# Layer 2's keys, values and energy gate computed inside layer 1's recurrence, and a reordered start of the dense experts

## The diff under test

In a1, layer 2's values (8 pieces of two sequences), the energy gate (7 small DVE operations and one turning), its spreading (8 pieces) and the gated keys (8 pieces) are done in single steps of the recurrence, at the step numbers listed in `VALUES_AT` to `KEYS_AT`, in the PSUM banks of a1's inputs and gates. PE does a piece in the step itself in place of `keep_up(3)`, DVE or ACT takes it out in the next step. Layer 2's weights, bias and energies are loaded at a1's start into SBUF that f0 used; keys and values are kept in `g.rows` and `g.r` until a2. The block a2 then has only the norm and the queries ahead of its loop. In the dense experts, the first product of the second chunk is issued on PE ahead of the gates' turning, and DVE's first split of the hidden values stands ahead of its copy of the turned gates; PE's program of the expert loop has its first pass written out. a3 keeps its own keys and values and shares the two buffers.

```diff
-def over_experts_loop(eng, n_experts, body):
+def over_experts_loop(eng, n_experts, body, opening=None):
 
     if n_experts > 2:
-        with eng.Fori(0, n_experts // 2 - 1) as ep:
+        if opening:
+            opening(0, False)
+        with eng.Fori(1 if opening else 0, n_experts // 2 - 1) as ep:
             body(ep, False)
         body(n_experts // 2 - 1, True)
     else:
-        body(0, True)
+        (opening or body)(0, True)
...
-    def body(ep, last):
+    def body(ep, last, raised=0):
         steps = steps_of(ep, n_experts)
         for step in steps:
-            if not (last and step == steps[-1]):
+            if not (last and step == steps[-1]) and not (raised and step == steps[0]):
                 up(*next_step(*step))
             down(*step)
             _, i, c = step
             widen_tensor(pe, g, r, ep * 2 + (i + first_gate), c, r.sem[f"copied{c % 2}"], turn(*step))
 
+    def opening(ep, last):
+        body(ep, last, raised=1)
+
     up(0, 0, 0)
+    up(0, 0, 1)
     turn_gates_tensor(pe, g, r)
-    over_experts_loop(pe, n_experts, body)
+    over_experts_loop(pe, n_experts, body, opening)
...
     router_vector(dve, g, r, kind, where)
+    split_lo(0, 0, 0)
     turn_gates_vector(dve, g, r)
-    split_lo(0, 0, 0)
     over_experts_loop(dve, n_experts, body)
...
+        e.wide, e.keys, e.values = ret, g.rows, g.r
...
+        VALUES_AT, ENERGY_AT, TURN_ENERGY_AT = (18, 20, 24, 28, 30, 50, 52, 56), (54, 61, 62, 63, 66, 68, 70), 60
+        SPREAD_AT, KEYS_AT = (82, 84, 88, 92, 94, 97, 99, 101), (103, 105, 107, 109, 111, 113, 115, 117)
...
+        def aside(j):
+            return bank(g, IN_BANK if j % 2 else GATE_BANK)[:, 0:2 * S]
+
+        def piece(t, at):
+            return at.index(t) if t in at else None
...
+            sp.dma_start(g.a2_w[:, :], w["a2_w"]).then_inc(e.sem["w"], 16)
+            sp.dma_start(g.a2_bias[:, :], w["a2_bias"]).then_inc(e.sem["bias"], 16)
+            sp.dma_start(e.bv[:, :], w["a2_bv"].partition_broadcast(128)).then_inc(e.sem["bv"], 16)
+            sp.dma_start(e.raw[:, :].rearrange("p (b f) -> p b f", b=B), w["energy"].rearrange("b s f -> s b f")).then_inc(e.sem["raw"], 16)
...
+            def values_out(j):
+                dve.wait_ge(e.sem["v_mm"], j + 1)
+                out = e.values[:, j * 2 * HEADS * VW:(j + 1) * 2 * HEADS * VW].rearrange("p (t h c) -> p t h c", h=HEADS, c=VW)[:, :, :, 0:DH]
+                dve.tensor_tensor(out, aside(j).rearrange("p (t h c) -> p t h c", h=HEADS, c=DH),
+                                  e.bv[:, :].rearrange("p (h c) -> p h c", c=DH).unsqueeze(1).to_broadcast([128, 2, HEADS, DH]),
+                                  ALU.add).then_inc(e.sem["v_out"], 1)
+
+            def keys_out(j):
+                dve.wait_ge(e.sem["k_mm"], j + 1)
+                dve.wait_ge(e.sem["wide"], j + 1)
+                dve.scalar_tensor_tensor(out=pair_of_tiles(e.keys, j), in0=aside(j), scalar=g.a2_bias[:, 1:2],
+                                         in1=pair_of_tiles(e.wide, j), op0=ALU.add, op1=ALU.mult).then_inc(e.sem["k_out"], 1)
+
+            def energy(i):
...
+                if i == 6:
+                    dve.wait_ge(es["step"], 5)
+                    dve.tensor_scalar(e.gate[:, :], e.cols[:, :], 0.9, 0.1, ALU.mult, ALU.add).then_inc(es["gate"], 1)
...
+                if t == VALUES_AT[0]:
+                    dve.wait_ge(e.sem["bv"], 16)
+                    dve.wait_ge(e.sem["ones"], 1)
+                if piece(t - 1, VALUES_AT) is not None:
+                    values_out(piece(t - 1, VALUES_AT))
+                if piece(t, ENERGY_AT) is not None:
+                    energy(piece(t, ENERGY_AT))
+                if piece(t - 1, KEYS_AT) is not None:
+                    keys_out(piece(t - 1, KEYS_AT))
+            dve.wait_ge(e.sem["k_out"], B // 2)
+            dve.wait_ge(e.sem["v_out"], B // 2)
             states_lo(NCH - 1)
...
+            def wide(j):
+                act.wait_ge(e.sem["spread"], j + 1)
+                act.activation(pair_of_tiles(e.wide, j), aside(j), ACT.Copy).then_inc(e.sem["wide"], 1)
...
+                if piece(t - 1, SPREAD_AT) is not None:
+                    wide(piece(t - 1, SPREAD_AT))
...
+            def aside_drained(k):
+
+                if k >= 2:
+                    pe.wait_ge(e.sem["v_out"], sum(t < (k - 1) * TB for t in VALUES_AT))
+                if k == NCH - 1:
+                    pe.wait_ge(e.sem["step"], 1)
+
+            def values(j):
+
+                if j >= 2:
+                    pe.wait_ge(e.sem["v_out"], j - 1)
+                for i in range(2):
+                    b = 2 * j + i
+                    last = pe.matmul(aside(j)[:, i * S:(i + 1) * S], g.ctxt[:, b * S:(b + 1) * S],
+                                     g.a2_w[:, WV:WV + D], start=True, stop=True)
+                last.then_inc(e.sem["v_mm"], 1)
+
+            def turn_energy():
+                pe.wait_ge(e.sem["v_out"], B // 2)
+                pe.wait_ge(e.sem["rows"], 1)
+                pe.transpose(bank(g, GATE_BANK)[0:B, 0:S], e.rows[:, :], g.ident[:, :]).then_inc(e.sem["turned"], 1)
+
+            def spread(j):
+                pe.wait_ge(e.sem["gate"], 1)
+                if j >= 2:
+                    pe.wait_ge(e.sem["wide"], j - 1)
+                for i in range(2):
+                    b = 2 * j + i
+                    last = pe.matmul(aside(j)[:, i * S:(i + 1) * S], g.ident[0:B, b:b + 1].to_broadcast([B, 128]),
+                                     e.gate[:, :], start=True, stop=True)
+                last.then_inc(e.sem["spread"], 1)
+
+            def keys(j):
+                if j >= 2:
+                    pe.wait_ge(e.sem["k_out"], j - 1)
+                else:
+                    pe.wait_ge(e.sem["wide"], B // 2 - 1 + j)
+                pe.matmul(aside(j), g.a2_w[:, WK:WK + D], pair_of_tiles(g.ctxt, j), start=True, stop=True).then_inc(e.sem["k_mm"], 1)
...
+                elif piece(t, VALUES_AT) is not None:
+                    inputs_drained(t)
+                    values(piece(t, VALUES_AT))
+                elif t == TURN_ENERGY_AT:
+                    turn_energy()
+                elif piece(t, SPREAD_AT) is not None:
+                    inputs_drained(t)
+                    spread(piece(t, SPREAD_AT))
+                    keep_up(1)
+                elif piece(t, KEYS_AT) is not None:
+                    keys(piece(t, KEYS_AT))
                 else:
                     keep_up(3)
...
-        q_all, k_all = sb(nc, ctx, p + "q_all", T), sb(nc, ctx, p + "k_all", T)
-        v_all = sb(nc, ctx, p + "v_all", B * HEADS * VW)
+        q_all = sb(nc, ctx, p + "q_all", T)
+        k_all, v_all = g.rows, g.r
...
-            pe.wait_ge(s["raw"], 16)
+            if not gated:
+                pe.wait_ge(s["raw"], 16)
+                for c in range(NCH):
+                    pe.matmul(bank(g, 4 + c), wt[:, WK:WK + D], chunk(g.ctxt, c), start=True, stop=True).then_inc(s["k_mm"], 1)
+                for c in range(NCH):
+                    for j in range(TPC):
+                        last = pe.matmul(seq(bank(g, c), j), seq(g.ctxt, c * TPC + j), wt[:, WV:WV + D], start=True, stop=True)
+                    last.then_inc(s["v_mm"], 1)
             for c in range(NCH):
-                pe.matmul(bank(g, 4 + c), wt[:, WK:WK + D], chunk(g.ctxt, c), start=True, stop=True).then_inc(s["k_mm"], 1)
-            if gated:
-                pe.wait_ge(e.sem["rows"], 1)
-                pe.transpose(bank(g, 0)[0:B, 0:S], e.rows[:, :], g.ident[:, :]).then_inc(e.sem["turned"], 1)
-                pe.wait_ge(e.sem["gate"], 1)
-                for b in range(B):
-                    last = pe.matmul(seq(bank(g, b // TPC), b % TPC), g.ident[0:B, b:b + 1].to_broadcast([B, 128]), e.gate[:, :],
-                                     start=True, stop=True)
-                    if b % TPC == TPC - 1:
-                        last.then_inc(e.sem["spread"], 1)
-            for c in range(NCH):
-                if gated:
-                    pe.wait_ge(e.sem["wide"], c + 1)
-                for j in range(TPC):
-                    last = pe.matmul(seq(bank(g, c), j), seq(g.ctxt, c * TPC + j), wt[:, WV:WV + D], start=True, stop=True)
-                last.then_inc(s["v_mm"], 1)
-            for c in range(NCH):
-                pe.wait_ge(s["v_out"], c + 1)
+                if not gated:
+                    pe.wait_ge(s["v_out"], c + 1)
...
-            def keys_out(c):
-                dve.wait_ge(s["k_mm"], c + 1)
-                dve.wait_ge(e.sem["wide"], c + 1)
-                dve.scalar_tensor_tensor(out=chunk(k_all, c), in0=bank(g, 4 + c), scalar=bias[:, 1:2], in1=chunk(e.wide, c),
-                                         op0=ALU.add, op1=ALU.mult).then_inc(s["k_out"], 1)
...
-            dve.wait_ge(s["bias"], 16)
-            dve.wait_ge(s["rows_bias"], 32)
-            dve.wait_ge(s["v_ones"], 1)
-            for c in range(NCH):
-                values_out(c)
```

(85 more changed lines are left out.)

32 lines of the change are left out of this document (12 added, 20 removed).

## What the kernel has to compute

```
# layer 0 and layer 3: dense experts with a router (relu MLP of 128 -> 512 -> 128)
gates = router(norm(x))                       # one gate per token and expert
x += sum_e gates[:, e] * (relu(norm(x) @ W1[e] + b1[e]) @ W2[e] + b2[e])

# layer 1: a recurrence over 128 time steps (16 sequences side by side)
state = tanh(M @ (gate[t] * state) + drive[t])

# layer 2: attention of 16 heads of 8; it reads x only for the queries
energy = mean(abs(ctxb), -1)                  # (16, 128)
gate   = where(energy / (max(energy, -1) + 1e-8) > 0.1, 1.0, 0.1)
q = norm(x) @ Wq + bq
k = (ctx @ Wk + bk) * gate                    # ctx and ctxb are inputs
v = ctx @ Wv + bv
x += softmax(q k' / sqrt(8)) v @ Wo + bo
```

## The kernel as it stood

| | before |
|---|---|
| median time | 1323.54 us |
| profiled execution, its own time | 1322.1 us |
| its span | 1320.2 us |
| PE busy | 1160.1 us (88%) |
| DVE busy | 893.1 us (68%) |
| ACT busy | 705.2 us (53%) |
| POOL busy | 424.8 us (32%) |
| a1: first and last start of the step's product of gate and state | 505.3, 623.3 us |
| a2: first instructions of its block | 755.9 us |
| a2: keys' matmuls on PE | 758.63 to 765.23 us |
| a2: spreading of the gate on PE | 766.94 to 773.27 us |
| a2: values' matmuls on PE | 773.20 to 779.38 us |
| a2: gated keys written by DVE | 780.03 to 782.75 us |
| a2: first scores on PE | 786.49 us |

### Profiler output for the unedited kernel

How to read it: one execution, slowest core, us unless ns; L and a number is a source line. 1 busy time by engine, 2 the same in 40 slices (tenths; PEclk the granted TensorE clock), 3 DMA queues, 4 the chain that set the end, 5 groups by cost and what they waited for, 6 DMA issues and landing times. The chain is left out here.

```text
span 1320.2 us, 22141 instructions
## 1 busy us (share of the span) xinstructions
PE 1160.1 (88%) x7702; PEld 830.3 (63%) x7702; DVE 893.1 (68%) x1720; ACT 705.2 (53%) x1295; POOL 424.8 (32%) x458
## 2 busy tenths in 40 slices
PE   4999999879999928999699799975999999899977
PEld 3878787657777714554565455654677677546655
DVE  3687778578888883332578844655888888845646
ACT  3766666357877733232366434543555555345545
POOL 3423233223343350000245515641222232235521
PEclk8999999879999967999699979995999999999969
DMA  5000000011010000000000000001000000000001
GB/s 171 2 1 1 1 1 2 0 35 33 16 32 0 1 10 1 1 0 1 18 13 18 10 11 1 2 6 47 17 18 17 17 17 0 13 1 2 2 17 32
DMA packets 16600, 19.59 MB, mean 15 GB/s; under 512 B 6784, under 2 KB 12800, under 8 KB 16512
## 3 DMA queue, kind: packets, MB, share of 16 engines
q1 hardware_dynamic: 15792, 16.25, 4.3%
q10 hardware_dynamic: 720, 2.16, 0.5%
HBM read 17.36 MB, written 1.05 MB: 14 GB/s over the span
## 5 line engine op out<-in xcount | busy, mean ns | idle before, releaser
L1043 DVE TENSOR_TENSOR f_h_lo<-f_h,f_h_hi 128x512 fp32r<-128x512 f32 x128 | 124.6, 973 | 21.5 <-ACT f_h_hi L976 18.4
L674 DVE TENSOR_TENSOR f_h_lo<-f_h,f_h_hi 128x512 fp32r<-128x512 f32 x144 | 118.3, 862 | 25.5 <-ACT f_h_hi L653 25.1
L1893 DVE TENSOR_REDUCE a_top<-psum 128x8 f32<-128x1024 f32 x64 | 78.4, 1225 | 79.2 <-PE psum L1647 79.2
L968 ACT ACTIVATE f_silu<-psum 128x512 f32<-128x512 f32 x128 | 75.9, 593 | 85.1 <-PE psum L69 85.0
L644 ACT ACTIVATE f_h<-psum,f_bias 128x512 f32<-128x512 f32 x144 | 97.6, 687 | 38.2 <-PE psum L69 37.8
L67 PE MATMUL psum<-f_h_hi,f_w_hi 128*128 128x512 f32 (+1 forms) x272 | 109.7, 403 | 5.2 <-DVE f_h_lo L1043 4.5
L1786 ACT ACTIVATE a_probs_t<-psum 128x1024 f32<-128x1024 f32 x64 | 65.5, 1024 | 79.1 <-PE psum L1663 79.1
L2061 POOL TENSOR_TENSOR a_probs<-a_probs,a_rden 128x1024 f32<-128x1024 f32 x32 | 60.8, 1901 | 145.4 <-DVE a_rden L2374 145.4
L68 PE MATMUL psum<-f_h_lo,f_w_hi 128*128 128x512 f32 (+1 forms) x272 | 107.0, 394 | 0.0
L69 PE MATMUL psum<-f_h_hi,f_w_lo 128*128 128x512 f32 (+1 forms) x272 | 106.2, 391 | 0.0
L1036 DVE TENSOR_TENSOR f_h<-f_silu,psum 128x512 f32<-128x512 f32 x128 | 87.3, 683 | 25.5 <-ACT f_silu L968 24.0
(11 more groups left out here) (316 smaller groups left out, 3074.9 us busy)
## 6 DMA issues: line engine op xcount, KB each, us to landing
f_raw<-in_f_w SPq DMA_DIRECT2D x9, 514.5 KB, 3.6
f_raw<-in_f_w SPq DMA_DIRECT2D x8, 544.0 KB, 3.5
a_qk<-in_a_w ACTq DMA_DIRECT2D x4, 512.0 KB, 7.2
f_raw<-in_f_w SPq DMA_DIRECT2D x8, 192.0 KB, 2.3
x_rows<-in_x SPq DMA_DIRECT2D x4, 256.0 KB, 9.4
ctxt<-in_ctx_t SPq DMA_DIRECT2D x4, 256.0 KB, 9.1
out_x<-x_rows SPq DMA_DIRECT2D x1, 1024.0 KB, 5.1
a_probs_t<-in_pick_expert SPq DMA_DIRECT2D x1, 512.0 KB, 3.6
```

Source lines behind the costliest of these rows:

```text
L674: dve.tensor_tensor(m.h_lo[q][:, h], m.h[q][:, h], m.h_hi[q][:, h].bitcast(F32), ALU.subtract).then_inc(s[f"h_lo{q}"], 1)
L968: act.activation(m.silu[k % 2][0:size, :], bank(g, 2 * (k % 2))[0:size, :], ACT.Silu).then_inc(s["silu"], 1)
L1043: dve.tensor_tensor(m.h_lo[q][0:size, h], m.h[q][0:size, h], m.h_hi[q][0:size, h].bitcast(F32), ALU.subtract).then_inc(s[f"h_lo{q}"], 1)
L1893: dve.tensor_reduce(top[b % 2][:, h * 2 * HG:(h + 1) * 2 * HG], bank(g, S_BANK, 2).rearrange("p (h t) -> p h t", t=S), AX.X, ALU.max, nega ...
```

## Measured

New time over old: 0.9946, so faster.

| | before | after |
|---|---|---|
| median time of 6 runs each | 1322.79 us (1320.35 to 1326.35) | 1316.20 us (1313.47 to 1317.92) |
| ratio of the times, 95% interval | | 0.9946 (0.9927 to 0.9965) |
| profiled execution, its own time | 1322.10 us | 1317.88 us |
| its span | 1320.2 us | 1316.0 us |

What follows compares the result with a forecast made beforehand. The prediction took order and waits, not an engine's rate, to set the time where the change acts. Its terms, -16 + 3.5 + 1.5 - 1 = -12 us, gave 1311.5 us, range 1305 to 1318.

Steps and rivals of the forecast that it cites:

- 16 us from layer 2's opening: In a2, with only norm and queries left ahead of the attention, the first scores start near 770, 16 us earlier.
- 3.5 at the start of its attention: In a2, the attention loop would start at about half clock, its PE-bound opening losing an estimated 3.5 us.
- 1.5 in the recurrence: In a1, the moved pieces would cost 0.05 us in each of some 31 steps, 1.5 us.
- 1 in layer 0's experts: In f0, filling PE's idle 1.16 us before the gates' turning would save 1 us.
- the tail of the opening: In a2, last turning to first scores, 3.3 us at nearly full clock before, would take 4.6 at 1.2 GHz.
- The last rows: In a2, the last normalised rows, there at 770.6 before, would come at about 765.5 without the gate's hold-up.
- Layer 3's experts: In f3, the reordered opening would give about 0, because ACT is late there.
- The opposite case: Pieces cost 15.5 us over 31 recurrence steps, plus expert-loop fetch and slow clock: about 1327 us; over 0.5% slower had chance 0.03.

## Afterwards

### Why the prediction was right in its direction and too high in its size

It was forecast that the kernel would take 1311.5 us, 12 less than before, by 16 us from layer 2's opening, less 3.5 at the start of its attention, less 1.5 in the recurrence, plus 1 in layer 0's experts. Measured were 1316.20 us, 6.6 less than before (ratio 0.9946, interval 0.9927 to 0.9965). That is inside the forecast range of 1305 to 1318 us, near its upper end, and faster by just over the half percent that was given a chance of 0.83; the interval reaches to less. By blocks, without the untouched first one, the profiles differ by 7.2 us where 12 were forecast. Of the 4.8 us between, 3.3 are in the recurrence, 0.4 in layer 2's attention and 1.5 in blocks that were put at nothing, and layer 0's experts gave 0.4 more than forecast.

The main cause of the gain: with keys, values and energy gate gone from its opening, layer 2's attention starts its first scores 18.3 us after the block's start instead of 30.7. The block got 12.1 us shorter. What took part of it back is the recurrence, 151.0 us before and 155.8 after, and in it the spreading of the gate.

- That layer 2's opening was bound by PE's order and the chain of waits and not by an engine's rate was right. The saving of 16 us was mis-sized: it was 12.4. The step that failed is the tail of the opening, from the last turning of rows to the first scores, taken as 3.3 us from the trace before and 4.6 at the lower clock; from the last rows (772.6) to the first scores (780.4) it was 7.8. The estimate assumed that three chunks would already have passed. But ACT's program copies the first turned chunk behind the last normalised rows. Before, those rows were long finished, so the order did not show. After, all four chunks had to pass one after another, 8.3 us from 772.11 to 780.41. With ACT's copies of the first chunks put between the rows, the first scores started 14.6 us after the block's start and the block took 116.1 us instead of 119.8. With PE kept at the higher clock by unused matmuls instead, they started after 16.2 us. The last rows were also 0.8 us later than estimated (done 10.5 us after the block's start, estimated 9.7): POOL's two products for the first keys, now free to start at 770.24, ran beside DVE's last two steps, and these took 0.99 us instead of 0.15 and 1.40 instead of 0.60. All seven profiles with the change show the 0.99 there.
- The 3.5 us for a slow clock at the start of the attention were not paid. The clock was 0.50 to about 777 us and 1.00 from 778 us, and the first scores start at 780.41; from there to the end the block takes 101.5 us, before 101.2. The step that failed is that the loop would start at the lower clock: turnings and queries were enough for the clock to come back before it. The longer tail was not needed for that. With ACT's copies between the rows the first scores started about as early as forecast (14.6 us after the block's start, forecast 14), the clock was back at 1.00 about 3 us before them, and the rest of the block took 101.5 us too. So a tail taken too short and a cost that did not exist cancelled by luck (12.5 us net forecast for the block, 12.1 measured).
- The 1.5 us for the recurrence were mis-sized; it was 4.8. The reason was wrong too: not each of the 31 steps costs a little. The steps with values, energies and keys cost 0.1 us in all. The steps with spreading (82 to 104) cost 5.6 us, and 1.0 us came back in the first steps, where the clock rose earlier in that execution. What was missed is that the spreading matmuls use 16 of PE's 128 rows. The trace before had a sign of it: while PE did this spreading in layer 2's opening, busy for 3.00 of 3.00 us (770 to 773), the clock was 0.50, though PE had stood idle for 1.60 us ahead of it, so this row alone decides nothing. With the same matmuls over 128 rows (112 of them zeros) these steps took 20.74 us, before the change 20.78, with 16 rows 26.41, and the kernel took 1308.38 us, ratio 0.9887 (0.9866 to 0.9909); its recurrence accounts for 5.0 of the 7.8 us by which this is below the changed kernel. There are two parts. About 1.0 us is steady: seven of the eight pieces cost 0.15 us each. The rest, 4.6 us, goes with the clock, at 0.50 from 596 to about 610 us, although PE was busy for 12.00 of 12.00 us between 596 and 608; in two other executions of the same recurrence the clock stayed at 1.00 and the steps took 21.8 us. With the unused matmuls of these steps cut to 16 rows as well, the clock fell nine steps earlier and the kernel took 1322.28 us, no less than before the change. With 128 rows and fewer columns it stayed at 1.00.
- In layer 0's experts 1 us was forecast and 1.4 came (211.1 us to 209.7); with their opening put back it was 211.1 again. Layer 3's experts, forecast at 0, changed by 0.2.
- The opposite case was that pieces delay the chain by half a microsecond in each of 31 steps. Delays of that size came only in the few steps at the lower clock, where the longest intervals are 1.82 us instead of 0.88, and by the clock and not by the pieces' length.
- Put at nothing: layer 2's experts took 0.5 us more and layer 3's attention 0.8. Layer 0's attention took 271.0 us before, 273.9 after, and 272.1 to 274.6 in the other kernels with the same code in it. Its length goes with the granted clock: behind its first 32 us the clock was at 0.50 for 18.5 us before and 22.6 after, for 19.2 us in the execution of 272.1, and for 24.2 to 24.4 in those of 273.8 to 274.6. So the 2.9 us are no work of the change's own. Why the clock falls at other moments in the same code is not shown, and with one profile of the kernel before an effect of the change on those moments is not excluded. The medians (6.6 us less) agree with the sum of the other blocks (7.2 less).

### What to carry to other kernels

When a block loses the work that stood first in it, look at each engine's program order behind it: an order that cost nothing while another engine was late can be the next limit, and the durations of the old tail hold only if as many chunks are left in it. Work moved between the steps of a latency-bound loop can be free (here 23 pieces for 0.1 us), but look at its shape as well as its length: matmuls over a few rows lowered PE's clock for the steps around them, and zero rows that fill the array cost nothing that showed (20.74 us for the steps, 20.78 before). Where a forecast is a sum, compare it term by term, as two errors here cancelled within one block.

### What the runs showed of the hardware

- Rows in use count for the granted clock. With the same number of matmuls and columns, 16 rows in the spreading and the unused matmuls brought the clock to 0.50, with PE busy 23.00 of 23.00 us (mean clock 0.53), while at 128 rows it stayed 1.00 over 24.00 us with PE busy 23.72. The Trainium skill, "TensorE: Matmul & The Clock Gate", Part 1, says that the gate is set by how busy PE has been recently. Going by busy time in the records, it would have stayed open here; the measurement decides, and the kind of work counts too. The spreading matmuls over 128 rows had 112 rows of zeros, which speaks against the data as the reason. It is not quite excluded: the unused matmuls have data other than zero in 24 rows of their moving operand, and cut to 16 rows they lost 8 of these.
- With a mixture of both kinds the fall came in two of four executions of the same recurrence, and at different steps (95 and about 100), so one profile of such a stretch is not enough. The same page says that the moment at which the clock rises varies from run to run; here the moment of the fall does too, by 5 us (596 and 601 us).
- A matmul over 16 rows between matmuls over 128 cost 0.15 us of step time in seven of the eight spreading steps at full clock, and nothing in one. That the weight load behind it started together with its matmul and not 0.11 us ahead is seen in the timelines; that this is the cause of the 0.15 us is only argued.
- DVE's product of 128x4 values, both inputs in SBUF, took 0.99 us beside POOL's product of 128x512 and 0.15 us alone, in all seven profiles with the change. The Trainium skill, "GPSIMD Engine Reference", section 1, names the SBUF interfaces that POOL shares with DVE, with contention for DVE instructions of two SBUF inputs; this row agrees.
